# VectorE's order in a recurrent layer: products q k, heads and gating ahead of the later pair's layer norm

## The diff under test

VectorE's instructions of the iterations from 0 on are put in another order; nothing else is changed.

```diff
                         alpha(0)
                         logits()
                         alpha(1)
+                        qk(0)
+                        qk(1)
+                        heads()
+                        gates()
                         stats()
-                        qk(0)
-                        gates()
-                        qk(1)
                         normalise()
-                        heads()
```

## The program it belongs to

```python
xn = layernorm(x)                                # x: (16, 2048, 1024)
q, k = xn @ W_q.T, xn @ W_k.T                    # 8 heads x 64
v = xn @ W_v.T                                   # 1024
b = (q * k).sum(-1) / 8                          # one number per head and step
alpha = xn @ W_alpha_w.T + W_alpha_b
a = -softplus(alpha).sum(-1)                     # log decay per head and step
# scan over time, in logs and with signs:
#   ln = logaddexp(a + ln, b)
#   state = exp(a) * state + exp(b) * v          # per head
#   y = (state / exp(ln)).sum(over heads)
s = y @ W_o.T
logits = xn @ router_w.T + router_b
gating = softmax(logits).astype(bfloat16)        # 8 experts
lora = einsum(xn @ lora_A, lora_B, gating)       # rank 8
g = silu(xn @ base_w.T + base_b + 2 * lora)
out = x + s * g
```

## The kernel as it stood

| what | value |
|---|---|
| time, median of 3 runs | 603.72 us (598.47 to 607.33) |
| the profiled execution's own time | 607.91 us |
| span of its slowest core (all: 589.7 to 606.4) | 606.4 us |
| TensorE (PE) busy | 525.0 us, 87% |
| VectorE (DVE) busy | 388.7 us, 64% |
| ScalarE (ACT) busy | 265.2 us, 44% |
| GpSimd (POOL) busy | 293.4 us, 48% |
| granted TensorE clock, by core | 0.954 to 0.972 of full speed |
| chain that ended last, by engine | PE 39%, DVE 26%, DMA 21%, ACT 5%, issue 3%, POOL 3% |

### One profiled run, no edit

The page is one execution under the profiler, slowest core; times in us unless marked ns, Lnnn a source line. Parts: engine busy times, 40 slices in busy tenths (PEclk is TensorE's granted clock), DMA queues, the critical chain, the costliest instruction groups (busy, mean ns, idle before and its releaser), DMA issues.

```text
span 606.4 us, 8489 instructions; the slowest of 8 cores (589.7 to 606.4 us)
## 1 busy us (share of the span) xinstructions
PE 525.0 (87%) x2864; PEld 236.9 (39%) x2864; DVE 388.7 (64%) x724; ACT 265.2 (44%) x454; POOL 293.4 (48%) x367
## 2 busy tenths in 40 slices
PE   0676799999699897989998998999899989988994
PEld 0333344444344343434443444444344434433431
DVE  2387446486757486595868576868687875753422
ACT  0324423445436272543736463737363634533411
POOL 6000073483462537355473627463738374647433
PEclk9989699999999798999999899999999989997998
DMA  8999920221505033141404050504131130212111
GB/s 163 216 206 172 220 82 24 66 74 71 139 35 175 1 110 101 43 167 36 175 35 175 1 207 3 198 11 162 50 149 61 72 138 36 105 43 97 69 71 69
DMA packets 14273, 61.03 MB, mean 101 GB/s; under 512 B 2060, under 2 KB 2316, under 8 KB 11416
## 3 DMA queue, kind: packets, MB, share of 16 engines
q1 hardware_dynamic: 12360, 51.02, 23.8%
q0 software_dynamic: 1872, 9.47, 9.4%
HBM read 53.05 MB, written 16.91 MB: 115 GB/s over the span
## 4 chain that ended last, share of the span: by engine, by line
PE 39%; DVE 26%; DMA 21%; ACT 5%; issue 3%; POOL 3%; SPq 1%; POOLq 0%; DVEq 0%
PE r L642 27%; DMA x<-x 10%; DVE xx L486 5%; DVE bst L546 5%; DMA wk_h<-wk 5%; DMA Ls<-Lp 4%; PE r L658 3%; DVE Gs L624 3%; DVE Ws L445 3%; PE r L810 3%; PE r L771 2%; DMA Lbc<-Ls 2%; ACT xnT L279 2%; POOL E L265 2%; DVE Mx L483 2%
## 5 line engine op out<-in xcount | busy, mean ns | idle before, releaser
L265 POOL TENSOR_SCALAR E<-Lbc,cN 128x128 f32<-128x128 f32 x256 | 189.0, 758 | 85.6 <-DMA Lbc<-Ls 85.3
L642 PE MATMUL r<-wb_h,xnT 128*128 128x512 bf16 x512 | 133.5, 408 | 0.0
L247 POOL TENSOR_TENSOR x<-Gs,x 128x1024 f32<-128x1024 f32 x32 | 76.7, 2397 | 84.1 <-DVE Gs L624 84.1
L642 PE MATMUL r<-wvo_h,xnT 128*128 128x512 bf16 x512 | 113.1, 379 | 1.5 <-DVE Gs L624 1.5
L624 DVE TENSOR_TENSOR Gs<-Gs,r 128x512 f32<-128x512 f32 x64 | 39.7, 682 | 98.4 <-PE r L810 98.4
L402 ACT ACTIVATE Gs<-r 128x512 f32<-128x512 f32 x64 | 38.2, 597 | 107.3 <-PE r L771 107.3
L642 PEld LDWEIGHTS r<-wb_h,xnT 128*128 128x128 bf16 x512 | 51.7, 103 | 70.1 <-issue 20.6
L642 PEld LDWEIGHTS r<-wvo_h,xnT 128*128 128x128 bf16 x512 | 49.3, 98 | 59.1 <-issue 2.3
L252 POOL TENSOR_SCALAR_AFFINE_SELECT Wb<-Ws 128x256 bf16<-128x256 f32 x16 | 6.6, 411 | 135.4 <-DVE Ws L445 135.4
L445 DVE TENSOR_REDUCE Ws<-E 128x128 f32<-128x1024 f32 x32 | 61.9, 1936 | 10.0 <-ACT E L290 10.0
L642 PE MATMUL r<-wal_h,xnT 128*128 128x512 bf16 x256 | 63.4, 405 | 0.0
(11 more groups left out here) (102 smaller groups left out, 643.2 us busy)
## 6 DMA issues: line engine op xcount, KB each, us to landing
x<-x SPq DMA_DIRECT2D x32, 512.0 KB, 7.6
Lbc<-Ls SPq DMA_DIRECT2D x16, 1024.0 KB, 6.0
out<-x SPq DMA_DIRECT2D x32, 512.0 KB, 2.7
wv_h<-wv POOLq DMA_DIRECT2D x2, 1024.0 KB, 34.5
wo_h<-wo POOLq DMA_DIRECT2D x2, 1024.0 KB, 45.8
wb_h<-wb POOLq DMA_DIRECT2D x2, 1024.0 KB, 59.5
wal_h<-wal POOLq DMA_DIRECT2D x2, 512.0 KB, 11.1
wq_h<-wq POOLq DMA_DIRECT2D x2, 512.0 KB, 18.0
```

What stands on the lines that cost most here:

```text
L247: e.tensor_tensor(xt[:], Gs[q][:], xt[:], op=ALU.add)._wait_ge(s["sg"], 4 * p + 2 * q + 2).then_inc(s["res"], 1)
L265: ins = e.tensor_scalar(E[:, j * 128:(j + 1) * 128], Lbc[:, j * 128:(j + 1) * 128], cN[:, j:j + 1], 0.0, op0=ALU.subtract, op1=ALU.max)
L642: ins = e.matmul(dst, xt[:, k * 128:(k + 1) * 128], w[:, k * cols + c0:k * cols + c0 + blk], start=(first and k == 0), stop=(last and k == 7))
```

## Timing with the edit

Change in run time: -3.1%.

The kernel with the new order takes 584.04 us (582.63 to 585.39, 4 runs) against 602.13 us for the kernel before in the same comparison: a ratio of 0.9693, 95% interval 0.9611 to 0.9775. It is 18 us faster, and the slowest core's span in the profiled execution fell from 606.4 to 583.6 us.

A forecast was written before the change was run, and what follows sets the result against it. TensorE, busy 87% of the span, and its idle time inside each pair set the end. Removing 26.1 us of gate waits, less twelve times 0.9, gains 15.3: 603.7 becomes 588.4 us, 8 times in 10 between 577 and 600.

The forecast's parts named there:

- The wait goes: TensorE's gate projection no longer waits for the first product q k: about 26 us of idle time go.
- About 0.9 us comes back per iteration: Later statistics delay the table load and SiLUs, so TensorE's closing sums wait about 0.9 us for the third SiLU, twelve times.
- One term: VectorE's two products with sums, put at 1.4 us between k's end at 365.5 and the later statistics.
- Normalisation cost nothing: On VectorE, normalisation ends near 373.4, ahead of its transposes at 377.8, and costs nothing.
- The share of x: The statistics' 23.8 us wait for the load of x lies inside the gate's 26.1 us, not a second gain.
- the sum: Whole kernel: 26.1 us of gate waits less twelve times 0.9 is 15.3, so 603.7 becomes 588.4 us.
- The slower outcome: x lands later still, holding statistics and all SiLUs; nothing won, 0.9 us paid twelve times, 614 us; chance of slower 0.05.

## Afterwards

### Why the prediction was right

**The main cause.** TensorE's gate projection waited for the first product q k, and VectorE, which takes its instructions in order, had the statistics of a later pair in front of that product, statistics that often waited for a load of x. The change takes the product out from behind them. The kernel went from 602.13 to 584.04 us (ratio 0.9693, 0.9611 to 0.9775); with the first product alone put ahead of the statistics it took 575.31 us (0.9497, 0.9434 to 0.956), and with both products left behind the statistics, and second product, heads and gating only put ahead of the normalisation, 603.68 us (0.9969, 0.9936 to 1.0003). The forecast was 588 us, 577 to 600, with 0.6 for faster by over 2%.

**The wait goes: right.** The prediction took the gate's wait for the first product, 26.1 us in twelve times on the slowest core, to vanish wholly. It has no row in the trace after. The Trainium skill, "PSUM — Partial Sum Buffer", section "Engine vs sequencer instructions", says that ScalarE's and VectorE's queues are strict FIFO. The trace agrees: in the kernel before, k ended at 365.49 but the product (L465) started at 366.83, directly behind the statistics (L546, L551), which had waited 1.03 us for x.

```profile
363.99 1.29 DVE L546 BATCH_NORM_STATS2 bst<-x 128x6 f32<-128x512 f32 x2 [1.03 <-DMA x<-x]
...
366.70 0.21 DVE L551 BATCH_NORM_AGGREGATE mv<-bst 128x2 f32<-128x12 f32 x1
366.83 0.64 DVE L465 TENSOR_TENSOR qs<-qs,r 128x512 f32<-128x512 f32 x1
```

**About 0.9 us comes back per iteration: right in place and size.** The prediction let the statistics end later, with reciprocal deviation, table load and SiLUs behind them, so that the closing sums wait for the third SiLU 0.9 us each. Measured: 11.4 us in twelve times, 0.95 us each. That this is the price of moving the second product, heads and gating ahead as well is shown by the run with the first product alone ahead: no such wait on any core, and a time of 575.31 us, 8.7 us below the whole change. In one iteration compared the statistics start 3.0 us behind k's end (forecast 2.9) and the sums 1.2 us earlier than before, as forecast. One term was read wrongly without harm: 1.4 us is one product with its sum (0.64 and 0.69), not both, but the first is done while k still runs, so only the second counts behind k. Normalisation cost nothing, as forecast: its transposes wait for it nowhere in the loop.

**The share of x: too large.** The prediction said that all 23.8 us of the statistics' wait for x lie inside the 26.1 us. They do not: two of those ten waits, 0.97 and 9.39 us, are at the start of the program, before any gate, and 13.5 us are in the loop. The other half is the statistics' own time: with the wait for x taken away from the old order (the statistics then read an earlier pair) the gate still waited 11.7 us, and that kernel took 586.59 us. This did not touch the sum, which used only the 26.1.

**What the sum left out: the clock.** The prediction counted idle time only. Behind the two longest of these waits, 4.75 and 3.35 us, the granted clock of the gate stage was 0.85 and 0.76 of full speed; in six of the twelve gate stages behind a wait for the product it was below 1.00, and after the change it is 1.00 in all twelve. The gate's two groups of matmuls took 146.7 us in place of 159.3 (122.4 + 24.3 against 133.5 + 25.8). On the slowest cores the account then closes to within 1 us. From the start of the first gate stage to the start of the last one it was 130.05 to 587.39, 457.34 us, and is 133.64 to 564.61, 430.97 us: 26.4 us less, against 26.1 - 11.4 + 12.6 = 27.3. The first gate stage started 3.6 us later in the execution after, which leaves the 22.8 us by which the spans differ.

**Why 588 was near 584 all the same.** The mechanism was right, but that the size came out so near is in part luck, because two errors have opposite signs. The rows came from an execution of 607.9 us and its slowest core, while the sum was taken from the median, 603.7. Cores with shorter waits gain less: core 1 had 17.2 us of this wait, has 11.3 us of the new one, and from the start of its first gate stage to that of its last it went from 441.1 to 431.2 us, so 9.9 us. Taking the longest wait from a median overstated the gain, and leaving out the clock understated it: the forecast gain was 15.3 us, the medians differ by 18.1 us and the slowest cores' spans by 22.8.

**The slower outcome** had x land so late that the statistics would hold the SiLUs as long as they had held the product. It did not come up: after the change the statistics wait for x on no core later than the first 33 us of the program, which lie ahead of the loop.

**The cores come together.** Their spans were 589.7 to 606.4 us and are 578.4 to 583.6. The landing of x differs between cores, and it was the part of the gate's wait that did: without the wait for x, in the old order, the gate's wait is 11.4 to 12.2 us on every core.

### What to carry to other kernels

When the busiest engine waits for a short instruction of another one, look at what stands in front of that instruction in its own stream, above all whether something there waits for a load. Move only that instruction ahead: what is moved with it pushes back the work behind, here statistics whose result a third engine needs ahead of its table load and SiLUs, and that gave back about a third of what the one move gains (8.7 us by the medians, of the 604.95 - 575.31 = 29.6). An idle time can cost more than its length, here some 11 us of slower matmuls beside 26.1 us of waits, so look at the granted clock of the stage behind it, and take the sum from the core and execution from which the rows come.

### What the runs showed of the hardware

A subtraction of two 128x128 tiles on VectorE (L486) takes 2.25 us in thirteen of the sixteen pairs of the kernel before and 0.29 us in the first three. GpSimd was idle in two of these three; in the other, at 112.16, it ran L265, which subtracts a column from one tile, from 107.81 to 113.34. VectorE's timeline at this place and inside the loop:

```profile
112.16 0.29 DVE L486 TENSOR_TENSOR xx<-Mx 128x128 f32<-128x128 f32 x1
...
381.52 2.25 DVE L486 TENSOR_TENSOR xx<-Mx 128x128 f32<-128x128 f32 x1
```

GpSimd's timeline of the same kernel at the second place:

```profile
381.15 2.47 POOL L247 TENSOR_TENSOR x<-Gs,x 128x1024 f32<-128x1024 f32 x1
```

There the subtraction ends at 383.77, just behind GpSimd's addition (L247) at 383.62. In the run with the first product alone ahead, one pair had the subtraction at 2.82 us (174.96 to 177.78) and the addition to 177.63, and the scan ahead of it at 1.05 in place of 0.67 us; TensorE's next alpha stage then waited 1.36 us for ScalarE in place of 0.40. On that kernel's slowest core this wait came to 8.0 us in all, against 4.8 with the whole change; the 3.2 us more are about what separates 8.7 from 11.4, though that the addition causes all of them is not shown. The Trainium skill, "GPSIMD Engine Reference", section "Specifications", says that GpSimd's interface to SBUF is shared with VectorE, with contention for VectorE instructions that have two SBUF inputs. The trace agrees for this subtraction, which has two, beside the addition, but not beside L265, where it took 0.29 us as with GpSimd idle; no run here took the addition away, so the cause was read from the times and not tried.
